# Fewer filler products on TensorE in the opening of a batched Newton-Schulz kernel

## What was changed

`keep_busy(n, kind, s, b)` claims the bank of that turn and issues n products. The numbers go down from 11, 2, 1, 2, 3, 6 to 7, none, 1, 1, 1, 3 up to the first `aa`, and from 8, 7, 7 to 4, 4, 4 in the three later places; 47 products become 25. Nothing else is changed; the claim that the dropped call made is made by `mean_product` itself.

```diff
@@ -1499,32 +1499,31 @@
                     nc.tensor.matmul(into[:, 0], sum_w[:], sum_w[:], start=True, stop=True)
 
             pe.wait_ge(consts_ready, 1)
-            keep_busy(11, "at", 0)
+            keep_busy(7, "at", 0)
             pe.wait_ge(eye_ready, 1)
             pe.wait_ge(consts_ready, 3)
             every = range(BATCHES)
             at(0, 0)
-            keep_busy(2, "mean", 0)
             mean_product(0)
             keep_busy(1, "at", 0, 1)
             at(0, 1)
-            keep_busy(2, "mean", 1)
+            keep_busy(1, "mean", 1)
             sq_product(0)
             mean_product(1)
             at(0, 2)
-            keep_busy(3, "at", 0, 3)
+            keep_busy(1, "at", 0, 3)
             sq_product(1)
             at(0, 3)
-            keep_busy(6, "mean", 2)
+            keep_busy(3, "mean", 2)
             mean_product(2)
             aa(0, 0)
             sq_product(2)
-            keep_busy(8, "pn", 0, 0)
+            keep_busy(4, "pn", 0, 0)
             pn(0, 0)
-            keep_busy(7, "pp1", 0, 0)
+            keep_busy(4, "pp1", 0, 0)
             pp1(0, 0)
             aa(0, 1)
-            keep_busy(7, "pn", 0, 1)
+            keep_busy(4, "pn", 0, 1)
             pn(0, 1)
             aa(0, 2)
             mean_product(3)
```

## The program it belongs to

```python
A = _gn(x)                       # 16 groups of 2 channels: minus mean, over sqrt(var + 1e-5)
A2 = A.reshape(b_s * c, n_c, n_c)
normA = jnp.sqrt(jnp.sum(A2 * A2, axis=(1, 2)))
Y = A2 / normA[:, None, None]
Z = I
for _ in range(5):
    T = 0.5 * (3.0 * I - jnp.matmul(Z, Y))
    Y = jnp.matmul(Y, T)
    Z = jnp.matmul(T, Z)
return x + (Y * jnp.sqrt(normA)[:, None, None]).reshape(x.shape)
```

## Where the time went without the edit

| what | value |
|---|---|
| time of the kernel, median of 3 | 329.24 us |
| the profiled execution's own time | 329.7 us |
| its span on the slowest core (core 6) | 328.2 us |
| spans of the 8 cores | 326.4 to 328.2 us |
| mean granted TensorE clock, cores | 0.996 to 1.000 |
| TensorE busy (L1499 is the filler) | 319.3 us, 97% |
| VectorE / ScalarE / GpSimd busy | 243.0 / 211.4 / 175.2 us |
| first run of filler (x22), on cores 0 / 2 / 6 | 4.85 / 4.13 / 5.03 us |

### Profiler output for the unedited kernel

The page is one execution under the profiler, slowest core; times in us unless marked ns, Lnnn a source line. Parts: engine busy times, 40 slices in busy tenths (PEclk is TensorE's granted clock), DMA queues, the critical chain, the costliest instruction groups (busy, mean ns, idle before and its releaser), DMA issues.

```text
span 328.2 us, 9437 instructions; the slowest of 8 cores (326.4 to 328.2 us)
## 1 busy us (share of the span) xinstructions
PE 319.3 (97%) x2818; PEld 317.8 (97%) x2818; DVE 243.0 (74%) x531; ACT 211.4 (64%) x498; POOL 175.2 (53%) x145
## 2 busy tenths in 40 slices
PE   8999999999999999999999999999998999999993
PEld 8999999999999999999999999999998999999993
DVE  2889999699589968799869987896878146614633
ACT  1373998558656696658973797659883553855160
POOL 0023646125998677745966668646974654806000
PEclk9999999999999999999999999999999999999999
DMA  6980031211366545774386435634374433232206
GB/s 162 241 225 17 3 96 35 64 35 43 98 138 179 143 99 135 146 204 100 75 187 180 121 86 142 133 97 100 76 177 102 99 93 102 58 74 73 58 3 128
DMA packets 47105, 35.49 MB, mean 108 GB/s; under 512 B 5456, under 2 KB 38224, under 8 KB 47056
## 3 DMA queue, kind: packets, MB, share of 16 engines
q1 hardware_dynamic: 47056, 34.89, 43.3%
HBM read 8.39 MB, written 8.39 MB: 51 GB/s over the span
## 4 chain that ended last, share of the span: by engine, by line
PE 81%; SPq 9%; issue 3%; POOL 2%; DVE 1%; DMA 1%; ACT 0%; DVEq 0%; POOLq 0%; ACTq 0%
PE bank L1396 71%; SPq L401 7%; PE bank L1499 4%; PE bank L1391 4%; SPq L397 2%; DMA p_n<-blocks_p 1%; PE bank L1411 1%; POOL w_n L472 1%; POOL p_n L485 1%; DVE blocks_a L938 1%; ACT a_n L601 0%; DVE p_t L1023 0%; PE bank L1387 0%; PE bank L1377 0%; PE bank L1373 0%
## 5 line engine op out<-in xcount | busy, mean ns | idle before, releaser
L485 POOL TENSOR_TENSOR p_n<-blocks_p,eye_pd 32x512 f32<-32x512 f32 x48 | 60.9, 1269 | 38.9 <-DVE blocks_p L938 33.4
L472 POOL TENSOR_TENSOR a_n<-a_n,eye_p 128x512 f32<-128x512 f32 x31 | 39.0, 1276 | 52.1 <-DVE blocks_a L938 31.5
L1396 PE MATMUL bank<-p_n,p_t 128*128 128x128 f32 x512 | 61.5, 276 | 2.0 <-DMA p_n<-blocks_p 1.5
L1396 PEld LDWEIGHTS bank<-p_n,p_t 128*128 128x128 f32 x512 | 59.1, 192 | 2.8 <-issue 2.7
L472 POOL TENSOR_TENSOR w_n<-w_n,eye_p 128x512 f32<-128x512 f32 x32 | 39.9, 1276 | 14.4 <-DVE blocks_w L938 9.1
L601 ACT ACTIVATE a_n<-x_sb,a_bias,a_scale 128x128 f32<-128x128 f32 x116 | 46.1, 484 | 1.4 <-DVE a_bias L885 0.7
L505 POOL TENSOR_TENSOR x_sb<-x_sb,y_t 128x512 f32<-128x512 f32 x28 | 34.9, 1277 | 21.8 <-ACT y_t L653 21.6
L1023 DVE SCALAR_TENSOR_TENSOR p_t<-bank,eye 128x512 f32<-128x512 f32 x32 | 21.4, 686 | 24.4 <-PE bank L1396 24.1
L635 ACT ACTIVATE v_t<-bank 128x512 f32<-128x512 f32 x32 | 19.1, 596 | 28.8 <-PE bank L1396 28.8
L653 ACT ACTIVATE y_t<-bank,out_scale 128x128 f32<-128x128 f32 x112 | 29.7, 392 | 11.5 <-PE bank L1396 11.4
L623 ACT ACTIVATE y_t<-bank 128x512 f32<-128x512 f32 x32 | 18.6, 595 | 24.4 <-PE bank L1396 24.2
(11 more groups left out here) (88 smaller groups left out, 578.2 us busy)
## 6 DMA issues: line engine op xcount, KB each, us to landing
x_sb<-x SPq DMA_DIRECT2D x32, 256.0 KB, 6.2
out<-x_sb SPq DMA_DIRECT2D x31, 256.0 KB, 3.9
p_n<-blocks_p SPq DMA_DIRECT2D x120, 64.0 KB, 2.0
a_t<-blocks_a SPq DMA_DIRECT2D x84, 64.0 KB, 2.0
w_t<-blocks_w SPq DMA_DIRECT2D x72, 64.0 KB, 2.0
out<-x_sb SPq DMA_DIRECT2D x2, 128.0 KB, 3.6
```

Of the source, the lines that this page charges most:

```text
L472: return nc.gpsimd.tensor_tensor(tile[:, bs(b)], tile[:, bs(b)], on_batch(eye_p1), ALU.add)
L485: return nc.gpsimd.tensor_tensor(dst[rows, i], blocks_p[rows, i], eyes, ALU.add)
L1396: ins = nc.tensor.matmul(into[:, i], lhs_t(m), rhs(m), start=True, stop=True)
```

## Expected

The prediction took VectorE's chain to bound the opening and TensorE to wait little from 28 us on; gains of 3.1 us, less 0.5, took 329.2 to 326.6 us, range 325.2 to 330.0 us.

## Timing with the edit

Run time stayed within half a per cent, up by 0.44%.

The kernel with fewer filler products takes 330.52 us (median of 6 runs, 330.30 to 332.12) where the kernel before takes 329.50 us (6 runs, 329.19 to 329.56): the ratio is 1.0044, with a 95% interval of 1.0026 to 1.0062. It is slower, though it does less: by 1.0 us in the medians, and by about 1.5 us in the ratio.

What follows compares the result with a forecast made beforehand.

Steps and rivals of the forecast that it cites:

- the opening would gain about 2 us at the first mean: First mean in the opening: without two products before it, it comes at 6.1 to 6.2 us, not 8.21; 2.0 us gained.
- the opening in all would gain 3.1 us, less 0.5: Opening: 2.0 us at the first mean, 0.5 before P's first transpose, 0.3 for each run of seven; 0.5 taken off.
- from 28 us on TensorE waits for only 1.9 us: From 28 us to the end: TensorE waits only 1.9 us in total, so the opening's gain is carried almost whole.
- The way to the other side: Opening: TensorE's clock rises later or falls back, costing 3 to 4 us, about 330.5 us; slower, chance 0.19.

## Looking back

### Why the prediction was wrong

The main cause of the measured 1.0044 is that the shorter program moved TensorE's code fetches into bursts of transfers: with the same filler columns issued in fewer, wider products, so that only the program was 88 instructions shorter, the kernel took 331.26 us against 329.46 us before (ratio 1.0062, 1.0043 to 1.0082). With the filler cut as in the change, but 88 satisfied waits in the program, it took 328.45 us (0.9974, 0.9960 to 0.9988). A code fetch is one packet of 16 KB; where one fell into a burst of transfers that SyncE issues one after another, an issue often took over 1 us in place of 0.6 (119 of the 120 such issues after the change had a fetch under way), and the transfers landed late. That the length of the program sets the time is shown by runs; that it does so through these fetches is read from where they stand in the traces. From 28 us on TensorE idled 1.9 us on the median core before the change and 3.8 us after it, which is as much as the opening had gained (1.8 us). What makes the time more than the old one stands on single cores: in the profiled execution the five cores that kept their clock ended at 326.3 to 327.4 us, no later than before, and the three that lost it at 328.6 to 330.4 us.

Point by point:

- That the opening would gain about 2 us at the first mean: right on core 6, from which it was worked out (6.08 us in place of 8.21), but that was one of the two largest gains of the eight. On the median core the first mean came at 6.40 us in place of 7.80, so 1.4 us earlier.
- That the opening in all would gain 3.1 us, less 0.5: too much. By TensorE's 200th product instruction, fillers not counted, the median core was at 35.4 us in place of 37.2, so 1.8 us; cores that kept their clock gained 0.9 to 2.5 us. VectorE met the loads of x on the way: on core 6 it waited 0.45 and 0.49 us for parts of the first step that had long landed before.
- That from 28 us on TensorE waits for only 1.9 us, so that the gain would be carried almost whole to the end: this is the step that failed. Low waiting did not mean that there was slack. The 12 transfers that bring the transposed matrices of the second of the eight steps (step 1) ended just in time before the change (last issue at 46.17 us on core 1, 2.0 us to landing, and the product that needs them started at 48.40 us). After it TensorE came 1.6 us earlier, and one issue of 1.26 to 1.91 us in place of 0.60 on every core made it wait 0.7 to 1.4 us there. The median core had 0.8 us left at 64 us, and nothing at its last product (322.6 against 322.4 us). This was not the law of the kernel, but the place of the code fetch: with the program padded, the issues took 0.60 us, there was no wait, the median core was 1.7 us ahead at 64 us and 2.5 us ahead at its last product (319.9 us). Part of that is not the filler's: with the waits in, fetches met 92 transfers on all cores, against 166 in the kernel before.
- The way to the other side was named: that the clock would rise late or fall, for about 330.5 us. It did fall, from 12 us on, on three of eight cores in the profiled execution. These ended last (328.6 to 330.4 us, where the others took 326.3 to 327.4). So the named time was met, but by two causes, of which the forecast knew one, and that the number agrees is in part luck; a chance of 0.19 was too low. How much of the median the clock makes up is open: filler put back in the middle took the fall away, and gave 331.23 us with the shorter program and 329.29 us with the padded one, no less than 330.52 and 328.45 us without it, with single cores 3 to 4 us late.

On cores 4 and 6 the clock fell a second time, about 250 us, right behind a wait for transfers of 1.85 and 1.94 us. The product group of core 6 there:

```profile
251.22 5.43 PE L1396 MATMUL bank<-p_n,p_t 128*128 128x128 f32 x32 [1.94 <-DMA p_n<-blocks_p]
```

It took 3.81 us on core 6 before, behind a wait of 1.10 us, with no fall. There the delayed transfer went with two costs, the wait and then 1.6 us at the lower clock. But a long wait did not always bring a fall: on cores 2 and 7 of the same execution it was 1.72 and 1.76 us, and 2.0 us on a core of the kernel with the middle of the filler put back, and the clock stayed up on all three.

### What to carry to other kernels

Where one engine issues its transfers in bursts and the next stage starts as the last one lands, the length of another engine's program is a parameter: compare the longest issue in each burst and the packets on the instruction queue before believing that deleted instructions are free, and test a deletion with as many satisfied waits in its place. Look where the fetches then fall, too: 40 waits put in for a deletion of 40 instructions did not keep this fetch out of the burst. A kernel that waits little is not therefore a kernel with slack; look at how late the transfers were before the change. And filler that holds a clock is worth judging over many executions and all cores, as the slowest core sets the time, and which cores rise late or fall differed from execution to execution.

### What was not expected of the hardware

- A fetch of TensorE's code, one packet of 16 KB, stood beside issues of transfers on SyncE's queue that took 0.83 us in the median in place of 0.58 us, and over 1 us in 77 of 166 cases (14 of 2,042 without a fetch). Of 91 issues of over 1 us, 90 had a fetch under way. How the one holds up the other was not tried.
- The profile gave a granted clock of 1.00 for the first 6 us of core 6 before the change, while the first filler's instructions took 0.229 us each against 0.111 us later. In all these traces the clock's record of a core begins with its first rise, at 4.3 to 17.2 us, and the time before it counts as no loss in the mean.
- Waits already satisfied are cheap, but not free: the median core went from the 48th to the 200th of its product instructions, which is from about 15 to 36 us, in 20.0 us after the change and in 20.6 us with 88 waits put in. The padded kernel is faster in spite of this.
